# Thirteen split tiles instead of eleven in a fused embedding and interaction tower

**Trace summary.** One profiled execution on the slowest core, in us unless ns is written; L12 is line 12 of the kernel. 1 busy time (PEld: TensorE's weight loads), 2 busy tenths in 40 slices (PEclk: granted clock), 3 DMA queues, 4 the chain that ended last, 5 costly groups with the idle time before them and its releaser, 6 DMA issues.

```text
span 2083.1 us, 27444 instructions
## 1 busy us (share of the span) xinstructions
PE 2030.6 (97%) x6728; PEld 1267.4 (61%) x6728; DVE 1856.0 (89%) x906; ACT 1672.8 (80%) x3095; POOL 1536.2 (74%) x772
## 2 busy tenths in 40 slices
PE   2899999999999999999999999999999999999999
PEld 1566666666666666666666666666666666666654
DVE  2899999999999999999999999999999999999981
ACT  3788888888888888888888888888888888888862
POOL 3678778778778778778778778778777777877740
PEclk9899999999999999999999999999999999999999
DMA  8787787777777777777778778778778778778720
GB/s 189 170 171 160 162 170 163 165 164 166 163 163 168 165 160 169 164 158 170 165 155 176 164 153 177 165 154 174 164 156 175 161 160 173 157 163 174 155 58 0
DMA packets 120866, 330.19 MB, mean 159 GB/s; under 512 B 25617, under 2 KB 42161, under 8 KB 120850
## 3 DMA queue, kind: packets, MB, share of 16 engines
q1 hardware_dynamic: 111746, 320.01, 71.7%
q0 software_dynamic: 8192, 8.40, 2.2%
q10 hardware_dynamic: 912, 1.59, 0.2%
HBM read 313.12 MB, written 16.78 MB: 158 GB/s over the span
## 4 chain that ended last, share of the span: by engine, by line
PE 96%; ACT 1%; DMA 1%; POOL 1%; DVE 1%; issue 0%; SPq 0%; DVEq 0%; ACTq 0%; POOLq 0%
PE acc L470 94%; POOL low L259 1%; PE h_a L537 1%; PE acc L537 0%; PE h_b L537 0%; DMA shifts<-x_twice 0%; ACT h_b L573 0%; ACT acc L590 0%; ACT high L556 0%; DVE low L402 0%; DMA base_sb<-in_table_base 0%; DVE cut L394 0%; SPq L307 0%; POOL gath L247 0%; DMA gath<-in_tables,rows_sb 0%
## 5 line engine op out<-in xcount | busy, mean ns | idle before, releaser
L259 POOL TENSOR_TENSOR low<-cut,high 128x1024 fp32r<-128x1024 f32 x448 | 1060.9, 2402 | 379.1 <-DVE low L402 331.6
L470 PE MATMUL acc<-whole,w_sb 128*128 128x512 f32 x2048 | 921.7, 593 | 0.0
L556 ACT ACTIVATE high<-cut 128x2048 fp32r<-128x2048 f32 (+1 forms) x384 | 682.0, 1776 | 227.4 <-DVE cut L394 224.3
L470 PEld LDWEIGHTS acc<-whole,w_sb 128*128 128x128 f32 x2048 | 388.3, 190 | 389.9 <-issue 368.7
L470 PE MATMUL acc<-high,w_high 128*128 128x512 f32 x1408 | 542.3, 466 | 45.9 <-ACT high L556 44.3
L247 POOL DMA_INDIRECT gath<-in_tables,rows_sb x256 | 462.7, 1808 | 112.5 <-issue 62.4
L394 DVE TENSOR_TENSOR cut<-h_b,shifts 128x2048 f32<-128x2048 f32 x192 | 437.7, 2280 | 11.7 <-ACT h_b L573 11.7
L470 PE MATMUL acc<-high,w_low 128*128 128x512 f32 x1408 | 438.8, 393 | 0.0
L394 DVE TENSOR_TENSOR whole<-h_a,shifts 128x2048 f32<-128x2048 f32 x192 | 437.5, 2279 | 0.0
L470 PE MATMUL acc<-low,w_high 128*128 128x512 f32 x1408 | 415.3, 413 | 4.3 <-DVE low L402 2.8
L402 DVE TENSOR_TENSOR low<-cut,high 128x2048 fp32r<-128x2048 f32 x128 | 293.4, 2292 | 139.2 <-ACT high L556 137.2
(11 more groups left out here) (37 smaller groups left out, 671.2 us busy)
## 6 DMA issues: line engine op xcount, KB each, us to landing
shifts<-x_twice SPq DMA_DIRECT2D x512, 256.0 KB, 5.9
shifts<-x_twice SPq DMA_DIRECT2D x256, 512.0 KB, 8.6
x<-x_twice SPq DMA_DIRECT2D x256, 128.0 KB, 2.7
x_twice<-gath SPq DMA_DIRECT2D x256, 64.0 KB, 1.6
gath<-in_tables,rows_sb POOLq DMA_INDIRECT x256, 8.6
w_sb<-in_w_whole ACTq DMA_DIRECT2D x1, 576.0 KB, 7.2
shifts<-in_wt SPq DMA_DIRECT2D x1, 512.0 KB, 3.6
whole<-in_w_cut ACTq DMA_DIRECT2D x1, 448.0 KB, 6.0
```

The source lines that it names most:

```text
L259: op = pool.tensor_tensor(low[r][:, e, :], made(c, unit)[:, e, :], high[r][:, e, :].bitcast(f32), ALU.subtract)
L470: last = pe.matmul(acc[:, cols], w, x[:, cols], start=start, stop=stop)
L556: act.activation(high[r][:, 0:n, :], made(c, unit)[:, 0:n, :], ACT.Copy).then_inc(high_made, 1)
```

**Starting point.**

| | us |
|---|---|
| median of three runs | 2082.86 (2080.23 to 2083.5) |
| profiled execution, its own time | 2084.86 |
| its span in the profile | 2083.1 |
| TensorE busy | 2030.6 (97%) |
| VectorE busy | 1856.0 (89%) |
| ScalarE busy | 1672.8 (80%) |
| GpSimd busy | 1536.2 (74%) |

**Task.**

```python
e = stack([tbl_f[ids[:, f]] for f in range(32)], axis=1)   # 1024 x 32 x 64
h, finals = e, []
for i in (0, 1):                                            # W0: 128 x 32*32, W1: 128 x 64*32
    z = einsum('bhd,bmd->bhmd', h, e).reshape(batch, H * 32, 64)
    o = relu(einsum('bcd,oc->bod', z, W[i]) + b[i][None, :, None])
    if i == 0: h = o[:, :64]; finals.append(o[:, 64:])
    else:      finals.append(o)
z = sum(concatenate(finals, axis=1), axis=-1)               # 1024 x 192
h = concatenate([z, dense_ctx], axis=1)                     # 1024 x 208
h = relu(h @ W_top1 + b_top1); h = relu(h @ W_top2 + b_top2)
y = h @ W_top3
```

**Change tried.** Unit b2 is now split in both tiles and b3 in one, both with lows on GpSimd: 13 split tiles, 9 and 4. A unit with one split tile has its product in the whole ring and parts of its own. The back shift tiles have one set, loaded for the next chunk after a3 of this one; the front ones keep two. x4 of a chunk is requested as soon as l0_1 of the chunk before it is made. The row sums of a gather are taken between two lows. The square's two rounded parts are made in one operation. ScalarE now takes four sums early instead of eight, and rounds b3, a2 and l0_0 in another order about the spreads.

```diff
-POOL_LOWS = {("b", 0): 2, ("b", 1): 2, ("b", 2): 1, ("l0", 1): 2}
+POOL_LOWS = {("b", 0): 2, ("b", 1): 2, ("b", 2): 2, ("b", 3): 1, ("l0", 1): 2}
 DVE_LOWS = {("a", 2): 2, ("l0", 0): 2}
-SUMS_EARLY = 8
+SUMS_EARLY = 4
...
-        shifts = [sb(f"shifts{p}", [128, SHIFTS, COLS]) for p in range(2)]
+        front = [sb(f"front{p}", [128, FRONT, COLS]) for p in range(2)]
+        back = sb("back", [128, BACK, COLS])
...
+        high_one = sb("high_one", [128, 1, COLS], f32r)
+        low_one = sb("low_one", [128, 1, COLS], f32r)
...
 # GpSimd's step
                 low_part(c, ("b", 0))
                 if is_zero(c):
                     low_part((0, 1), ("l0", 1))
+                if exists(after(ahead(c))):
+                    rows(after(ahead(c)))
                 low_part(c, ("b", 1))
                 low_part(c, ("b", 2))
+                low_part(c, ("b", 3))
                 if exists(after(ahead(c))):
                     gather(after(ahead(c)))
...
 # SyncE's step
                     sp.wait_ge(squares_made, number(c) + 2)
-                    wait_stored(ahead(c))
                     if is_zero(c):
                         sp.wait_ge(unit_made, count(pairs, (0, 1), ("l0", 1)))
-                    else:
-                        sp.wait_ge(unit_made, count(pairs, c, ("a", 0)))
+                    wait_stored(ahead(c))
+                    if not is_zero(c):
+                        sp.wait_ge(unit_made, count(pairs, after(c), ("l0", 1)))
                     load_x4(ahead(c))
-                    load_shifts(ahead(c), 0, PAIR, front0_in)
+                    sp.wait_ge(unit_made, count(pairs, c, ("a", 0)))
+                    load_front(ahead(c), 0)
                     sp.wait_ge(unit_made, count(pairs, c, ("a", 1)))
-                    load_shifts(ahead(c), PAIR, FRONT, front1_in)
+                    load_front(ahead(c), 1)
+                if exists(after(c)):
                     sp.wait_ge(unit_made, count(pairs, c, ("a", 3)))
-                    load_shifts(ahead(c), FRONT, SHIFTS, back_in)
+                    load_back(after(c))
...
 # ScalarE
-                x = x4[0:FIELDS, :]
-                act.activation(squares, x, ACT.Square)
-                act.activation(squares_parts[0:FIELDS, :], x, ACT.Square)
-                act.activation(squares_parts[FIELDS:2 * FIELDS, :], x, ACT.Square).then_inc(squares_made, 1)
+                act.activation(squares, x4[0:FIELDS, :], ACT.Square)
+                act.activation(squares_parts[0:2 * FIELDS, :], x4[0:2 * FIELDS, :], ACT.Square).then_inc(squares_made, 1)
...
                 high_part(c, ("b", 2))
                 if exists(after(c)):
-                    spread_b(after(c))
                     sums0(after(c), 0, SUMS_EARLY)
+                high_part(c, ("b", 3))
                 high_part(c, ("a", 2))
                 if exists(after(c)):
+                    spread_b(after(c))
+                if exists(ahead(c)):
+                    high_part(ahead(c), ("l0", 0))
+                if exists(after(c)):
                     spread_a(after(c))
                 if exists(ahead(c)):
-                    high_part(ahead(c), ("l0", 0))
                     high_part(ahead(c), ("l0", 1))
                 if exists(after(c)):
                     sums0(after(c), SUMS_EARLY, CHUNK)
```

More of the change, by code:

```diff
@@ L17 @@
 FRONT = FULL0
+BACK = SHIFTS - FRONT
 L0 = [("l0", 0), "squares", ("l0", 1)]
@@ L31 @@
 CUT = [(u, e) for u in SPLIT if u[0] != "l0" for e in range(SPLIT[u])]
-SUMS_EARLY = 8
+SUMS_EARLY = 4
 RING_WHOLE = 4
-RING_SPLIT = 3
+RING_CUT = 3
 PARTS = 3
@@ L65, in dlrm_tower @@
         x4 = sb("x4", [128, COLS])
-        shifts = [sb(f"shifts{p}", [128, SHIFTS, COLS]) for p in range(2)]
+        front = [sb(f"front{p}", [128, FRONT, COLS]) for p in range(2)]
+        back = sb("back", [128, BACK, COLS])
         whole = [sb(f"whole{r}", [128, PAIR, COLS]) for r in range(RING_WHOLE)]
-        cut = [sb(f"cut{r}", [128, PAIR, COLS]) for r in range(RING_SPLIT)]
+        cut = [sb(f"cut{r}", [128, PAIR, COLS]) for r in range(RING_CUT)]
         high = [sb(f"high{r}", [128, PAIR, COLS], f32r) for r in range(PARTS)]
         low = [sb(f"low{r}", [128, PAIR, COLS], f32r) for r in range(PARTS)]
+        high_one = sb("high_one", [128, 1, COLS], f32r)
+        low_one = sb("low_one", [128, 1, COLS], f32r)
         relu1 = sb("relu1", [OUTS, COLS])
@@ L88, in dlrm_tower @@
         w0_stage = stage[:, 0:FULL0, :]
[L89 to L98, removed]
+        w0_mi_stage = cut[RING_CUT - 1][:, 0, 0:FULL0 * OUTS].rearrange("p (t o) -> p t o", o=OUTS)
+        w1_stage = stage[:, FULL0:FULL0 + STAGED, :]
+        assert FULL0 + STAGED <= PAIR * COLS // OUTS
+        assert BATCH == COLS and T1 // 128 <= BACK and T2 // 128 + 2 <= FRONT
+        top1 = back[:, 0:T1 // 128, :]
+        top2 = front[0][:, 2:2 + T2 // 128, :]
+        wt1_0 = front[0][0:FEATS0 + DENSE, 0, 0:T1]
+        wt1_1 = front[0][:, 0, T1:2 * T1]
+        wt2_sb = front[0][:, 1, :].rearrange("p (k n) -> p k n", n=T2)
         y_sb = x4[0:1, :]
@@ L121, in dlrm_tower @@
         front1_in = [sem(f"front1_in{p}") for p in range(2)]
-        back_in = [sem(f"back_in{p}") for p in range(2)]
+        back_in = sem("back_in")
         unit_made = sem("unit_made")
@@ L166, in dlrm_tower @@
         pairs = [x for x in order if x[1] != "squares"]
-        whole_units = [x for x in pairs if x[1] not in SPLIT]
+        whole_units = [x for x in pairs if SPLIT.get(x[1]) != PAIR]
+        cut_units = [x for x in pairs if SPLIT.get(x[1]) == PAIR]
+        single_units = [x for x in pairs if SPLIT.get(x[1]) == 1]
         split_units = [x for x in pairs if x[1] in SPLIT]
@@ L184, in made, with parts @@
         def made(c, unit):
-            if unit in SPLIT:
-                return cut[place(split_units, RING_SPLIT, c, unit)[0]]
+            if SPLIT.get(unit) == PAIR:
+                return cut[place(cut_units, RING_CUT, c, unit)[0]]
             return whole[place(whole_units, RING_WHOLE, c, unit)[0]]
-        def part(c, unit):
-            return place(split_units, PARTS, c, unit)[0]
+        def parts(c, unit):
+            if SPLIT[unit] == PAIR:
+                r, last = place(cut_units, PARTS, c, unit)
+                return high[r], low[r], last
+            _, last = place(single_units, 1, c, unit)
+            return high_one, low_one, last
         def cut_weights(unit):
@@ L236, in _, with rows @@
             pool.wait_ge(ids_in, 32)
+            def rows(c):
+                p = c[1]
+                if not is_first(c):
+                    pool.wait_ge(gathered[p], c[0] * (16 * PER_GROUP))
+                pool.tensor_tensor(rows_sb[p][:, :], ids_sb[:, bass.ds(number(c) * PER_GROUP, PER_GROUP)],
+                                   base_sb[:, 0:1].to_broadcast([128, PER_GROUP]), ALU.add).then_inc(rows_ready, 1)
             def gather(c):
@@ L241, in gather @@
                     pool.wait_ge(stored[p], c[0] * (16 * GROUPS))
-                pool.tensor_tensor(rows_sb[p][:, :], ids_sb[:, bass.ds(number(c) * PER_GROUP, PER_GROUP)],
-                                   base_sb[:, 0:1].to_broadcast([128, PER_GROUP]), ALU.add).then_inc(rows_ready, 1)
                 pool.wait_ge(rows_ready, number(c) + 1)
@@ L252, in low_part @@
             def low_part(c, unit):
-                r, last = place(split_units, PARTS, c, unit)
+                h, l, last = parts(c, unit)
                 if last:
@@ L258, in low_part @@
                 for e in range(n):
-                    op = pool.tensor_tensor(low[r][:, e, :], made(c, unit)[:, e, :], high[r][:, e, :].bitcast(f32),
-                                            ALU.subtract)
+                    op = pool.tensor_tensor(l[:, e, :], made(c, unit)[:, e, :], h[:, e, :].bitcast(f32), ALU.subtract)
                 op.then_inc(pool_low_made, 1)
             for n in range(3):
+                rows((n // 2, n % 2))
                 gather((n // 2, n % 2))
@@ L299, in twice, with load_shifts @@
                 return x_dram[bass.ds(number(c), 1), :, :, :].rearrange("a r f n -> (a r f) n")
-            def load_shifts(c, lo, hi, done):
+            def load_shifts(c, to, lo, hi, done):
                 x = twice(c)
@@ L306, in load_shifts, with load_front, load_back @@
                     rows = bass.AP(src.tensor, src.offset, [[COLS, FIELDS], [GROUPS * COLS, hi - lo], [1, COLS]])
-                    sp.dma_start(shifts[c[1]][g * FIELDS:(g + 1) * FIELDS, lo:hi, :], rows).then_inc(done[c[1]], 16)
+                    sp.dma_start(to[g * FIELDS:(g + 1) * FIELDS, :, :], rows).then_inc(done, 16)
+            def load_front(c, j):
+                to = front[c[1]][:, j * PAIR:(j + 1) * PAIR, :]
+                load_shifts(c, to, j * PAIR, (j + 1) * PAIR, (front0_in, front1_in)[j][c[1]])
+            def load_back(c):
+                load_shifts(c, back, FRONT, SHIFTS, back_in)
             def load_x4(c):
@@ L319, in _ @@
             load_x4((0, 0))
```

(44 more changed lines are left out.)

**Outcome.** The kernel now needs 2.5% more time.

The changed kernel takes 2134.95 us (median of four runs, 2134.7 to 2136.0) against 2082.53 us: a ratio of 1.0254, 95% interval 1.0237 to 1.0272. It is slower by 52 us. The profiled execution has a span of 2134.1 us at a granted TensorE clock of 0.994 of full speed.

What follows compares the result with a forecast made beforehand. TensorE was taken to bind the kernel before; 45 us off it would give 2038 us. With the chain through GpSimd's lows, 30.5 to 30.6 us per step keeps 30 us of the 45: 2052 us, range 2034 to 2080.

Steps and rivals of the forecast that it cites:

- two more split tiles as worth about 45 us to TensorE: On TensorE, two more split tiles per chunk save 0.71 us, 45 us over 64 chunks: 2038 us if TensorE alone binds.
- Its price of a split tile: On TensorE, a split tile is about 0.355 us cheaper than an unsplit one, read from one stretch of the profile.
- VectorE's wait of 137 us for ScalarE's rounding: VectorE's 137 us of waiting for ScalarE's high a2 should mostly go, since a2 no longer stands behind spread_b.
- The chain over later gathers, store, x4 and square: Later gathers delay store, x4 and the square; their chain back to GpSimd's lows was estimated at about 30.5 us per step.
- on engines with room: GpSimd has little room but enough: nine lows 21.3 us, gathers 8.4, row sum 0.2, together 29.9 of a 30.4 us step.
- The idle 5.2 us of GpSimd: GpSimd's idle time per step in the kernel before, counted as room for the two added lows.
- The 8.4 us of gathers in the forecast's sum: GpSimd's gathers per step, read from 1044.19 to 1052.60 us in the kernel before and added to lows and row sum.
- The way to a slower kernel that the forecast named: GpSimd's lows stand still or late gathers stall x4 and ScalarE: step 31.3 us, kernel 2098 us; chance of slower 0.13.

**Why the prediction was wrong.**

The forecast was 2052 us, faster; the kernel took 2134.95 us, slower by 2.5%. A low, below, is GpSimd's subtraction that makes the low part of one split tile; a product is VectorE's multiplication that makes a pair of tiles.

**What held.** The forecast took two more split tiles as worth about 45 us to TensorE, so 2038 us if TensorE alone binds. With the first layer-0 product reading from PSUM and all thirteen split tiles kept, the kernel took 2035.8 us, and 96% of the chain that ended last was TensorE's. Its price of a split tile held as well: between twelve and thirteen of them the step fell from 30.64 to 30.30 us, where the forecast had 0.355 us for one. VectorE's wait of 137 us for ScalarE's rounding also went, as forecast. The chain over later gathers, store, x4 and square, which I had put at 30.5 us a step, did not bind there: that same run had a step of 30.3 us (two of them from 999.04 to 1059.64 us).

**What failed: the step that put what the change adds "on engines with room".** It added up GpSimd alone, nine lows, gathers and row sum, 29.9 us in a step of 30.4, and put what VectorE and GpSimd do to each other at nothing, without a reason. They are not independent. A GpSimd low and a VectorE operation whose two inputs both lie in SBUF run one after the other. VectorE has five of these per step: two layer-0 products, two low parts and the squares' low part, 4 x 2.2 + 1.24 = 10.0 us (2.2 us from the start of one to the start of the next). With nine lows of 2.37 us, 21.3 us, that is 31.3 us of work that excludes itself, more than the 30.3 us of a step at TensorE's pace, before any gap between them; the measured step is 31.95 us.

In the kernel before, seven lows fitted into the part of the step in which VectorE multiplies h_a and h_b from PSUM: they ended at 1043.23 us, and the next product from SBUF began at 1045.08 us. That left 1.85 us of room, and two more lows are 4.7 us. The idle 5.2 us of GpSimd were not room: they were VectorE's time for its operations from SBUF. The kernel before, VectorE and then GpSimd:

```profile
1045.08 2.28 DVE L394 TENSOR_TENSOR cut<-x,shifts 128x2048 f32<-128x2048 f32 x1
```

```profile
1045.45 2.72 POOL L247 DMA_INDIRECT gath<-in_tables,rows_sb  x1 [0.30 <-issue]
1048.47 0.94 POOL L247 DMA_INDIRECT gath<-in_tables,rows_sb  x1 [0.30 <-issue]
```

A sign of it stood in that trace: the gather beside the product took 2.72 us and ended 0.81 us after it, the one that began while VectorE stood idle 0.94 us. The 8.4 us of gathers in the forecast's sum already held such waiting.

**The main cause, with its number.** The ninth low meets VectorE's first layer-0 product, and one holds the other. The two groups before, to set beside those of the page after:

```profile
L402 DVE TENSOR_TENSOR low<-cut,high 128x2048 fp32r<-128x2048 f32 x128 | 293.4, 2292 | 139.2 <-ACT high L556 137.2
...
L394 DVE TENSOR_TENSOR cut<-x,shifts 128x2048 f32<-128x2048 f32 x128 | 292.3, 2284 | 17.0 <-DMA shifts<-x_twice 17.0
```

In the changed kernel the layer-0 products went from 2284 to 3315 ns and VectorE's low parts from 2292 to 2792 ns on average, 128 of each: 132 + 64 = 196 us more on VectorE. Taking off the 137 us that it no longer waits for ScalarE leaves 59 us, close to the 52 us measured. By the step: of the 31.1 us before, 2.1 us were that wait, so VectorE's work alone is 29.0 us; with 196/64 = 3.1 us of collisions it is 32.1 us, and the step measured 31.95 us. With the first layer-0 product reading h_a in PSUM in place of x4, which changes its values and nothing of its size, order or waits, the kernel fell from 2135 to 2035.8 us; with another SBUF tile in place of x4 it stayed at 2136.2 us. Without the ninth low (twelve split tiles, the rest of the change kept) it took 2054.5 us; a collision of about 1.7 us a step was left there, and VectorE's slack took it. And one product of the kernel before, made to read both inputs from SBUF beside the lows, took that kernel from 2085 to 2121 us.

**The way to a slower kernel that the forecast named** was that lows stand still between operations or that late gathers stall x4 and ScalarE, with a step of 31.3 us. The step measured 31.95 us, and the mechanism was another one: operations of two engines that hold each other.

The Trainium skill says so on its page "SBUF — State Buffer", section "Who interferes with whom": "A DVE instruction with two SBUF inputs contends with a GpSimd instruction that reads SBUF", and one with at most one SBUF input, outside the modes in which VectorE (there "DVE") uses two ports, does not. The traces agree on both halves: with nine lows a step, group means of 2277 to 2286 ns for the products with one input in PSUM, and 3315 ns on average for the changed kernel's products with both in SBUF.

**What to carry to other kernels.**

Before moving elementwise work to GpSimd, list VectorE's operations by where their inputs lie. Add the time of those with both inputs in SBUF to that of GpSimd's elementwise operations (here 10.0 and 21.3 us): that sum, not GpSimd's busy share, has to fit into the step. Where it does not, moving one operand to PSUM or taking one operation off GpSimd helps: here the first took 99 us off the changed kernel (though with other values), the second 80 us. A sum that fits is not enough. The kernel before had 26.6 us of such work in a step of 31.1; one more product from SBUF made it 28.8 us, and with that product in the middle of the lows the kernel lost 36 us. So look at where the operations meet as well; and idle time of GpSimd that sits exactly beside such operations of VectorE is not free.

**What the runs showed of the hardware.**

- The exclusion works both ways and stretches whichever does not get its turn. In the changed kernel the product stood at 5.11 us beside a low of 2.35 us in one step, and the low at 4.45 us beside a product of 2.78 us in the next. After the low ended, VectorE's operation took another 2.15 us, so nearly all of it was still to do: it waits, it does not run at half speed.
- A VectorE operation that is already waiting can be passed over: the product issued at 1008.10 us waited through the end of one low and through the whole of the next, which began at 1008.71 us. In 35 of the 64 steps of the changed kernel the ninth low began so, after the product was issued and ahead of it. What decides the order stays open.
- The indirect gathers on GpSimd are held too. In the changed kernel one that began at 1011.22 us took 2.83 us and ended 0.84 us after the product from SBUF that ended at 1013.21 us; the next ended 0.82 us after the low part that ended at 1015.41 us. In the kernel before, the two that began while VectorE read from PSUM or stood idle took 0.96 us (from 1044.19 us) and 0.94 us (from 1048.47 us).
